# The lo parts of the gathered A matrices made on VectorE instead of GpSimd

**Trace summary.** The page is one execution under the profiler, slowest core; times in us unless marked ns, Lnnn a source line. Parts: engine busy times, 40 slices in busy tenths (PEclk is TensorE's granted clock), DMA queues, the critical chain, the costliest instruction groups (busy, mean ns, idle before and its releaser), DMA issues.

```text
span 165.7 us, 4286 instructions
## 1 busy us (share of the span) xinstructions
PE 155.5 (94%) x1158; PEld 150.0 (91%) x1158; DVE 124.1 (75%) x281; ACT 99.8 (60%) x353; POOL 118.3 (71%) x300
## 2 busy tenths in 40 slices
PE   4599689999999999999999999999999999999991
PEld 2158579999999999999999999999999999999991
DVE  3274669877788887788777887877787777878771
ACT  3273857666766676666667666766666667665510
POOL 1292889987788877777777888777787777884400
PEclk9999999999999999999999999999999999999999
DMA  5999025654565465665445654665675457344113
GB/s 133 367 350 359 0 67 201 201 206 100 150 185 188 178 190 190 190 193 190 138 131 155 195 169 175 193 192 190 150 209 161 151 143 180 116 115 124 63 63 127
DMA packets 13437, 28.08 MB, mean 169 GB/s; under 512 B 1891, under 2 KB 2148, under 8 KB 13414
## 3 DMA queue, kind: packets, MB, share of 16 engines
q1 hardware_dynamic: 10608, 19.14, 32.3%
q0 software_dynamic: 2560, 8.39, 21.6%
q10 hardware_dynamic: 246, 0.29, 0.7%
HBM read 19.42 MB, written 8.39 MB: 168 GB/s over the span
## 4 chain that ended last, share of the span: by engine, by line
PE 89%; DMA 2%; issue 2%; ACTq 1%; DVE 1%; DVEq 1%; ACT 1%; POOLq 1%; POOL 0%
PE out_ps L452 70%; PE x2t_ps L452 18%; DMA index<-in_indices 2%; PE b_ps L472 1%; ACT w_cat L293 1%; DVEq L131 1%; POOL w_cat L215 0%; DVE x2t L380 0%; POOLq L131 0%; ACTq L131 0%; DVE w_blk L358 0%; ACTq L260 0%; ACTq L262 0%; DVE out_sb L429 0%; ACTq L261 0%
## 5 line engine op out<-in xcount | busy, mean ns | idle before, releaser
L452 PE MATMUL out_ps<-w_cat,x2t_hi 128*128 128x256 f32 (+1 forms) x512 | 81.7, 301 | 1.9 <-POOL w_cat L215 1.5
L452 PEld LDWEIGHTS out_ps<-w_cat,x2t_hi 128*128 128x128 f32 x512 | 71.0, 190 | 3.8 <-ACT x2t_hi L273 2.1
L215 POOL TENSOR_TENSOR w_cat<-a_raw,w_cat 128x64 fp32r<-128x64 f32 x128 | 55.7, 465 | 26.0 <-ACT w_cat L293 25.9
L452 PE MATMUL out_ps<-w_cat,x2t_lo 128*128 128x256 f32 (+1 forms) x256 | 44.9, 298 | 0.2 <-DVE x2t_lo L385 0.2
L452 PEld LDWEIGHTS out_ps<-w_cat,x2t_lo 128*128 128x128 f32 x256 | 37.9, 191 | 0.4 <-DVE x2t_lo L385 0.4
L452 PE MATMUL x2t_ps<-w_blk,x_raw 128*128 128x128 f32 x256 | 35.6, 284 | 1.8 <-DVE w_blk L358 1.8
L452 PEld LDWEIGHTS x2t_ps<-w_blk,x_raw 128*128 128x128 f32 x256 | 33.8, 200 | 3.4 <-DVE w_blk L358 3.4
L222 POOL DMA_INDIRECT b_raw<-in_lora_b,b_row_of x32 | 32.2, 1005 | 5.2 <-issue 3.0
L273 ACT CAST x2t_hi<-x2t 128x512 fp32r<-128x512 f32 x32 | 19.9, 623 | 21.7 <-DVE x2t L380 21.7
L293 ACT CAST w_cat<-a_raw 128x64 fp32r x128 | 21.9, 240 | 16.5 <-PE out_ps L452 16.1
L279 ACT ACTIVATE b_mid<-b_raw,lo_rows 128x512 fp32r<-128x512 f32 x32 | 23.2, 724 | 11.8 <-DVE b_t L392 10.9
(11 more groups left out here) (33 smaller groups left out, 62.4 us busy)
## 6 DMA issues: line engine op xcount, KB each, us to landing
x_raw<-in_x SPq DMA_DIRECT2D x32, 256.0 KB, 4.0
out<-out_sb SPq DMA_DIRECT2D x31, 256.0 KB, 3.6
w_raw<-in_w SPq DMA_DIRECT2D x4, 256.0 KB, 4.7
a_raw<-in_lora_a SPq DMA_DIRECT2D x4, 256.0 KB, 6.1
b_raw<-in_lora_b,b_row_of POOLq DMA_INDIRECT x32, 4.1
s_all<-in_w SPq DMA_DIRECT2D x2, 128.0 KB, 2.6
s_all<-in_w ACTq DMA_DIRECT2D x2, 128.0 KB, 3.6
out<-out_sb SPq DMA_DIRECT2D x2, 128.0 KB, 1.8
```

Of the source, the lines that this page charges most:

```text
L215: last = pool.tensor_tensor(a_place(1, t, j), a_of(slots[j]), a_place(0, t, j).bitcast(fp32), ALU.subtract)
L452: return pe.matmul(out_, left, right, start=start, stop=stop, skip_group_check=True)
```

**Starting point.**

- median of 3 runs: 167.37 us (166.99 to 168.49)
- the profiled execution: 167.49 us, its span 165.7 us
- granted TensorE clock: 1.00
- PE busy: 155.5 us (94%)
- DVE busy: 124.1 us (75%)
- POOL busy: 118.3 us (71%), of it 55.7 us in the lo parts of A (128 instructions)
- ACT busy: 99.8 us (60%)
- the chain that ended last: PE 89% of the span

**Reference program.**

```python
# x: (128, 32, 512) fp32; the two index vectors have 128 entries
w = L0_cond_weights[itok_B_0_31]                 # (128, 32, 32), one block per batch row
b = L0_cond_biases[itok_B_0_31]
x = x + einsum('bct,bcd->bdt', x, w) + transpose(b, (0, 2, 1))

A  = L1_cond_lora_As[itok_B_0_23]                # (128, 512, 16)
Bm = L1_cond_lora_Bs[itok_B_0_23]                # (128, 16, 512)
base = einsum('bti,oi->bto', x, L1_cond_W) + L1_cond_b
h    = einsum('bti,bir->btr', x, A)
out  = x + base + einsum('btr,bro->bto', h, Bm) * 2
```

**Patch.** The function that makes the lo parts of A moves from GpSimd's program to VectorE's, with its four subtractions per tile, its slot registers and its wait. GpSimd keeps the gathers of B and the copies of b0. VectorE makes tiles 0 and 1 ahead of its sum over `s_all`, and tile t + 2 between the sum of x2t and the lo part of ht.

```diff
@@ gpsimd
-            def lo_of_a(t):
-                slots = four_of(1, t, mybir.EngineType.Pool)
-                pool.wait_ge(a_hi_done, t + 1)
-                for j in range(PER_TILE):
-                    last = pool.tensor_tensor(a_place(1, t, j), a_of(slots[j]), a_place(0, t, j).bitcast(fp32),
-                                              ALU.subtract)
-                last.then_inc(a_lo_done, 1)
...
             gather_b(1)
-            lo_of_a(0)
-            lo_of_a(1)
             place_b0(2)
...
                     place_b0(t + 3)
-                if t + 2 < TILES:
-                    lo_of_a(t + 2)
@@ vector
+            def lo_of_a(t):
+                slots = four_of(1, t, mybir.EngineType.DVE)
+                dve.wait_ge(a_hi_done, t + 1)
+                for j in range(PER_TILE):
+                    last = dve.tensor_tensor(a_place(1, t, j), a_of(slots[j]), a_place(0, t, j).bitcast(fp32),
+                                             ALU.subtract)
+                last.then_inc(a_lo_done, 1)
...
             lo_of_x2t(1)
+            lo_of_a(0)
+            lo_of_a(1)
             dve.wait_ge(blk_done, 2)
...
                     sum_x2t(t + 2)
+                    lo_of_a(t + 2)
                 lo_of_ht(t)
                 parts_of_b(t + 1)
```

**After the run.** Change in run time: +4.6%.

The changed kernel takes 174.96 us (median of 4 runs, 174.82 to 176.04) against 167.69 us before: the ratio is 1.0458, 95% interval 1.042 to 1.0495. It is slower, and inside the range that was given (167.0 to 178.0), but 2.0 us above the forecast.

What follows compares the result with a forecast made beforehand. The prediction took TensorE to bound the steady loop, with VectorE its nearest helper. From 167.4 us it took 1.0 us won at the start and added 6.6 us lost in the loop: 173.0 us, between 167.0 and 178.0.

Steps and rivals of the forecast that it cites:

- The main cause: Steady loop: four subtractions on VectorE ahead of the lo part of ht exceed about 0.4 us of slack, costing 6 to 7.5 us.
- The cost of the subtractions: VectorE, each loop tile: four 64-element subtractions take 0.55 us by instruction spacing, estimated at 0.6 to 0.7 us.
- the allowance for GpSimd and for the slot registers: VectorE in the loop: b0 copies running beside and four register loads raise 0.55 us to 0.6 to 0.7 us.
- TensorE's loss per tile: Steady loop: TensorE waits 0.2 to 0.25 us for the lo part of ht in each of some 30 tiles.
- the loop's 6.6 us for 30 tiles: Steady loop: TensorE's added waits over some 30 tiles, ranged 6 to 7.5 us, entered in the sum as 6.6 us.
- The spacing rule: VectorE instruction time, from 512- and 128-element instructions: about 0.07 us plus 1.07 ns per element, 0.13 to 0.14 us per subtraction.
- the start: Ahead of the loop: TensorE's 1.48 us wait for GpSimd's first lo parts shortens; 1.0 us won.
- the later sum over `s_all`: Ahead of the loop: VectorE's sum, awaited by ScalarE before placing blocks of w, comes about 1 us later.
- The rival: Loop: subtractions at little over 0.1 us each fit 0.4 us slack; 166.2 us; no own chance, within 1% given 0.18.

**Why the prediction was right in direction, and which step failed.**

**The main cause, as forecast.** The four subtractions were put on VectorE between the sum of x2t and the lo part of ht, which TensorE needs next. They take 0.56 us. TensorE had about 0.4 us to spare there: the lo part of ht ended 0.46 us before its load, and a load that waits for it follows after 0.05 us. The subtractions are 0.15 us more than that allows, and every round of the loop became 0.19 us longer (4.73 us for 4.55 us): 5.2 us over 28 rounds, of 7.5 us lost in the profiled executions. That place is the cause and not VectorE's load: with the subtractions moved one instruction later, behind the lo part of ht, the round was 4.55 us again and the kernel took 168.14 us, against 167.16 us before the change and 174.96 us with it. With two ahead and two behind, 0.27 us, the round was 4.54 us.

**The cost of the subtractions.** Read from the spacing of a 512-element and a 128-element instruction, four of 64 elements were to take 0.55 us, and 0.6 to 0.7 us with GpSimd beside them. They took 0.56 us in the loop, from the first start to the next instruction, and the allowance for GpSimd and for the slot registers was not needed there. So TensorE's loss per tile was put at 0.2 to 0.25 us and measured 0.19 us, and the loop's 6.6 us for 30 tiles came out at 5.4 us without the first tile (28 rounds and 0.18 us of the round before them), and at 5.7 us with it. The spacing rule, 0.07 us and 1.07 ns per element, agrees with the Trainium skill, "Vector Engine (DVE) Microarchitecture Reference", section "Measured stream behaviour on trn2", which puts built-in operations at about 75 ns each and 1.04 ns per column.

**The step that failed: the start.** It was forecast as 1.0 us won: TensorE would no longer wait 1.48 us for GpSimd's first lo parts, and the later sum over `s_all` would take back a part. That wait did vanish, but by the third tile the start was 2.28 us lost. Two things were missed.

First, the eight subtractions for tiles 0 and 1 delayed the sum over `s_all` by 1.46 us, not 1 us: its start moved from 17.20 to 18.66 us. By the forecast's own 0.6 to 0.7 us for four, eight would have been 1.2 to 1.4 us; and ahead of the second four VectorE sat idle for 0.18 us, in which it waited for nothing that the profile shows. ScalarE's blocks, its copy for B and its first hi part of ht stand in one queue behind that sum, so TensorE waited 0.97 us for the blocks and 1.37 us for that hi part. Nothing was won: the first tile's product with the hi part started at 23.82 us, and at 23.50 us before. The forecast had the later sum, but did not follow it through ScalarE's queue to TensorE. Another 0.26 us went behind the loop's own four subtractions ahead of the first lo part of ht, so that the second tile began 0.58 us late. With the sum put first and the subtractions behind it, the product started at 22.51 us, and the kernel took 172.37 us, 2.6 us less than with the change.

Second, no term stood for TensorE's clock. With those two gaps TensorE was busy for only 1.66 us between 20 and 24 us, and then its clock fell to the half level, 0.50 between 26 and 28 us. One round took 6.25 us for 4.73: 1.5 us. With the first two tiles back on GpSimd, or with the sum first, those two gaps are not there (others of 0.51 to 1.22 us are), and the profiled executions show the clock at 1.00. But the gaps do not bring the fall each time. With two subtractions ahead of the lo part of ht and two behind it, the profiled execution had the same gaps (0.92 and 1.37 us, TensorE busy for 1.71 us between 20 and 24 us), and the clock stayed at 1.00. Of the kernels with these gaps, the changed one had a mean clock of 0.979 to 0.99 in all four executions, the one with all four subtractions behind the lo part of ht 0.99 in five of ten, and the one with two and two 0.99 in two of nine. Of the kernels without them none fell below 0.995, except one execution of the kernel before (0.954), which still took 167.44 us. So the fall goes with the gaps; what decides it in a single execution stays open.

**The balance.** Forecast 167.4 - 1.0 + 6.6 = 173.0 us. Measured in the profiled spans: the start 0.6 us lost before the second tile (nearly half of it to the loop's own four subtractions), 1.5 us by the clock, 0.2 us in the second round, 5.2 us in the 28 rounds after it, 7.5 us in all. The loop was set about 1 us too dear, the start 3 us too cheap, the clock among them. The two errors cancel in part, so that the total came within 2 us of the forecast is in part luck. The rival, that the four would fit in the spare time and leave about 166.2 us, failed by their length: 0.56 us does not go into 0.4 us. Kept off the path it is nearly the time that was reached: with both places mended the kernel took 166.39 us, 0.6% below the kernel before (ratio 0.994, 0.9911 to 0.997).

**What to carry to other kernels.**

When work moves to another engine, its share of busy time says little; find the next thing that the bound engine waits for from that engine, read how long it lies ready before it is used (here 0.4 us), and put the moved work behind it or keep it under that. Do the same for the work ahead of the loop: an early result for one engine is worth nothing when it delays what a third engine needs for the step after. And a gap at the start can cost more than its length: in the changed kernel's profiled execution the clock fell after it, which cost 1.5 us more, while an execution of another kernel with the same gaps kept its clock.

**What the runs showed of the hardware.**

VectorE and GpSimd hold each other up, but only in some pairs. The groups of the kernel before, and then of the changed one (line, engine, shape, count, busy us, mean ns):

```profile
L215 POOL TENSOR_TENSOR w_cat<-a_raw,w_cat 128x64 fp32r<-128x64 f32 x128 | 55.7, 465 | 26.0 <-ACT w_cat L293 25.9
...
L380 DVE TENSOR_TENSOR x2t<-x2t_ps,bias 128x512 f32<-128x512 f32 x32 | 22.1, 692 | 10.7 <-PE x2t_ps L452 10.7
L207 POOL COPY bias<-b_all 128x32 f32 x128 | 27.9, 256 | 0.1
...
L392 DVE TENSOR_TENSOR b_t<-b_raw,b_mid 128x512 fp32r<-128x512 f32 x32 | 25.8, 807 | 0.0
L385 DVE TENSOR_TENSOR x2t_lo<-x2t,x2t_hi 128x512 fp32r<-128x512 f32 x32 | 24.5, 766 | 0.0
```

```profile
L207 POOL COPY bias<-b_all 128x32 f32 x128 | 37.8, 334 | 64.1 <-DVE x2t L368 63.8
...
L368 DVE TENSOR_TENSOR x2t<-x2t_ps,bias 128x512 f32<-128x512 f32 x32 | 22.1, 691 | 12.3 <-PE x2t_ps L451 12.3
...
L388 DVE TENSOR_TENSOR b_t<-b_raw,b_mid 128x512 fp32r<-128x512 f32 x32 | 22.1, 689 | 0.0
L373 DVE TENSOR_TENSOR x2t_lo<-x2t,x2t_hi 128x512 fp32r<-128x512 f32 x32 | 21.8, 682 | 0.1
```

With GpSimd's subtractions gone, the two VectorE subtractions that read both inputs from SBUF got 118 and 84 ns faster, while the sum that reads PSUM stayed at 691 ns. This gave VectorE back 6.4 us (3.7 + 2.7), off the path. GpSimd is held too (the profile's spans on GpSimd are rough): before the change one of its 128x64 subtractions, 311 ns at the least, took 1,421 ns (the longest, while VectorE's 1.22 us sum over `s_all` ran), and in one steady tile of the changed kernel the last of the four b0 copies, 199 ns at the least, took 0.67 us beside VectorE's 0.69 us instruction for B. The Trainium skill, "SBUF — State Buffer", section "SBUF: two separate sides", calls the port pair that the two engines share an exclusive lock, held for a whole instruction, and counts VectorE instructions with two SBUF inputs among those that take it, against a GpSimd instruction that reads SBUF. These numbers agree with both. The b0 copies show how much the order alone does: 334 ns when all four subtractions stood ahead of the lo part of ht, 224 ns when they stood behind it; before the change, with GpSimd's own subtractions between them, it was 256 ns.
